# Differential attention and routed feed-forward: the low half of k by a TensorE product and a ScalarE copy

### Which function is being tuned?

```python
q1 = heads(q1_w, hs); q2 = heads(q2_w, hs)      # heads(w, d): x @ w, split in 16 heads of 8
k1 = heads(k1_w, hs); k2 = heads(k2_w, hs)
att1 = softmax(where(causal, einsum('bhqd,bhkd->bhqk', q1, k1) * scale, -inf))
att2 = softmax(where(causal, einsum('bhqd,bhkd->bhqk', q2, k2) * scale, -inf))
y = einsum('bhqk,bhkd->bhqd', att1 - lam * att2, v)
x = layernorm(x + headnorm(y) @ c_w)            # then the feed-forward layer and its norm
```

### What was edited?

The low half of k is made as that of q: after the high half has been copied, TensorE adds its product with minus the identity onto `n_bank`, and ScalarE copies what is left into `part_lo[1]`. For batch i+1 both stand in slot 6, TensorE's product behind the slot's scores and ahead of the transposes of x, ScalarE's copy behind the slot's exponential and ahead of the copies of x1 and x. VectorE's subtraction goes. One semaphore becomes two.

```diff
-            def low_q(n):
-                act.wait_ge(part_left, n + 1)
-                nc.scalar.activation(part_lo[0][:], y_bank, ACT.Copy).then_inc(q_part_done, 1)
+            def low_part(n, j):
+                act.wait_ge((q_part_left, k_part_left)[j], n + 1)
+                nc.scalar.activation(part_lo[j][:], (y_bank, n_bank)[j], ACT.Copy
+                                     ).then_inc((q_part_done, k_part_done)[j], 1)
...
                     if s == 5 and live(i + 1):
                         high_part(i + 1, 1)
-                        low_q(i + 1)
+                        low_part(i + 1, 0)
+                    if s == 6 and live(i + 1):
+                        low_part(i + 1, 1)
...
-            def low_k(n):
-                dve.wait_ge(part_hi_done, 2 * n + 2)
-                nc.vector.tensor_sub(part_lo[1][:], n_bank, part_hi[1][:]).then_inc(k_part_done, 1)
...
                 for s in range(SLOTS):
-                    if s == 6 and live(i + 1):
-                        low_k(i + 1)
...
-            def take_high(n):
-
-                pe.wait_ge(part_hi_done, 2 * n + 1)
-                mm(y_bank, minus_ident[:], part_hi[0][:], start=False, stop=True, skip_group_check=True
-                   ).then_inc(part_left, 1)
+            def take_high(n, j):
+
+                pe.wait_ge(part_hi_done, 2 * n + j + 1)
+                mm((y_bank, n_bank)[j], minus_ident[:], part_hi[j][:], start=False, stop=True, skip_group_check=True
+                   ).then_inc((q_part_left, k_part_left)[j], 1)
...
                     if s == 5 and live(i + 1):
                         project(i + 1, 1)
-                        take_high(i + 1)
+                        take_high(i + 1, 0)
+                    if s == 6 and live(i + 1):
+                        take_high(i + 1, 1)
```

More of the change, by code:

```diff
@@ L329, in attention @@
     part_hi_done = sem("part_hi_done")
-    part_left = sem("part_left")
+    q_part_left = sem("q_part_left")
+    k_part_left = sem("k_part_left")
     q_part_done = sem("q_part_done")
@@ L682, in _ @@
             high_part(0, 1)
-            low_q(0)
+            low_part(0, 0)
+            low_part(0, 1)
             high_x(1)
@@ L870, in _ @@
             split_values()
-            low_k(0)
             low_x(1)
@@ L1129, in _ @@
             project(0, 1)
-            take_high(0)
+            take_high(0, 0)
+            take_high(0, 1)
             turn_x(1)
```

### What does the profiler show before the change?

How to read it: one execution, slowest core, us unless ns; L and a number is a source line. 1 busy time by engine, 2 the same in 40 slices (tenths; PEclk the granted TensorE clock), 3 DMA queues, 4 the chain that set the end, 5 groups by cost and what they waited for, 6 DMA issues and landing times. The chain is left out here.

```text
span 1394.2 us, 31271 instructions
## 1 busy us (share of the span) xinstructions
PE 1214.3 (87%) x10633; PEld 811.8 (58%) x10633; DVE 1047.4 (75%) x2377; ACT 963.4 (69%) x1516; POOL 902.7 (65%) x1447
## 2 busy tenths in 40 slices
PE   4899999999999989999999999833899999999873
PEld 3545655655555655565565565422677777777642
DVE  4678878978977977987987987424666666666897
ACT  1367777877776776777777776512688888888776
POOL 1156675688688687788778778663235555555576
PEclk9699999999999999999999998856899999999997
DMA  4222332232333233133233221013636666663453
GB/s 144 93 74 86 111 110 75 101 133 77 124 110 107 79 126 116 64 132 114 95 110 130 71 83 57 19 41 102 231 135 217 230 227 230 230 228 107 143 159 102
DMA packets 112230, 171.51 MB, mean 123 GB/s; under 512 B 13157, under 2 KB 61207, under 8 KB 106954
## 3 DMA queue, kind: packets, MB, share of 16 engines
q1 hardware_dynamic: 100554, 149.42, 31.4%
q0 software_dynamic: 9088, 16.94, 3.6%
q10 hardware_dynamic: 2432, 3.15, 0.6%
HBM read 78.83 MB, written 38.97 MB: 84 GB/s over the span
## 5 line engine op out<-in xcount | busy, mean ns | idle before, releaser
L815 DVE TENSOR_REDUCE maxima<-pair 128x2 f32<-128x512 f32 (+1 forms) x768 | 492.7, 683 | 132.0 <-PE pair L1023 130.7
L648 ACT ACTIVATE probs<-pair 128x1024 f32<-128x1024 f32 x384 | 392.9, 1023 | 93.2 <-PE pair L1012 89.8
L509 POOL TENSOR_SCALAR_AFFINE_SELECT probs<-probs 128x512 f32<-128x512 f32 (+1 forms) x384 | 300.9, 793 | 186.6 <-ACT probs L648 184.4
L1004 PE MATMUL pair<-k_stack,q_stack 31*128 31x256 f32 (+1 forms) x2048 | 221.3, 312 | 68.1 <-ACT probs L648 40.4
L1004 PEld LDWEIGHTS pair<-k_stack,q_stack 31*128 31x128 f32 x2048 | 152.5, 190 | 174.6 <-DVE maxima L815 120.4
L1421 POOL DMA_INDIRECT y_dram<-y_row,xin x156 | 154.4, 990 | 153.0 <-DVE y_row L1567 112.9
L1602 DVE TENSOR_TENSOR h_lo<-h,h_hi 128x512 fp32r<-128x512 f32 x220 | 165.5, 756 | 85.5 <-ACT h_hi L1484 85.5
L1012 PE MATMUL pair<-q_stack,k_stack 32*128 32x128 f32 (+1 forms) x2048 | 220.2, 313 | 3.9 <-ACT probs L648 3.8
L1063 PE MATMUL pair<-probs,v_aug 128*32 128x512 f32 (+1 forms) x2048 | 200.0, 510 | 0.0
L1023 PE MATMUL pair<-causal,ident_bf 128*128 128x256 bf16 (+1 forms) x768 | 183.9, 322 | 0.0
L632 ACT ACTIVATE y_sb<-pair 128x512 f32<-128x512 f32 x128 | 76.6, 598 | 114.4 <-PE pair L1063 114.4
(11 more groups left out here) (209 smaller groups left out, 2392.7 us busy)
## 6 DMA issues: line engine op xcount, KB each, us to landing
w_block<-w_dram SPq DMA_DIRECT2D x39, 1024.0 KB, 5.0
q_stack<-part_hi SPq DMA_DIRECT2D x64, 256.0 KB, 2.7
k_stack<-part_hi SPq DMA_DIRECT2D x64, 256.0 KB, 2.9
xin<-xs_dram SPq DMA_DIRECT2D x39, 260.0 KB, 4.7
q_stack<-part_lo SPq DMA_DIRECT2D x32, 256.0 KB, 2.9
k_stack<-part_lo SPq DMA_DIRECT2D x32, 256.0 KB, 3.3
w_block<-y_dram SPq DMA_DIRECT2D x16, 512.0 KB, 4.4
w_dram<-fw_hi SPq DMA_DIRECT2D x9, 512.0 KB, 3.2
```

What stands on the lines that cost most here:

```text
L509: nc.gpsimd.affine_select(out=v, in_=v, compare_op=ALU.is_ge, fill=0.0, base=0, pattern=[[0, v.shape[1]], [1, P]], channel_multiplier=-1). ...
L648: nc.scalar.activation(probs[s // 6][:, s % 6].rearrange("p b q -> p (b q)"), exp_pair[:].rearrange("p b q -> p (b q)"), ACT.Exp, scale=SC ...
L815: nc.vector.reduce_max(dst, src, AX.X).then_inc(max_done, 1)
L1004: mm(max_bank[(c + b) % 3][:, a * w:(a + 1) * w], q[r, g, at:at + P], k[r, g, m * T:m * T + w], start=(a == 0), stop=False, skip_group_che ...
```

### What were the times without the change?

| | |
|---|---|
| time, median of 3 runs | 1395.39 us (1394.59 to 1397.1) |
| the profiled execution | 1396.14 us, its span 1394.2 us |
| TensorE matmul (PE) busy | 1214.3 us, 87% of the span |
| VectorE (DVE) busy | 1047.4 us, 75% |
| ScalarE (ACT) busy | 963.4 us, 69% |
| GpSimd (POOL) busy | 902.7 us, 65% |
| between 400 and 700 us (attention), 300 us | PE 277.89, DVE 250.03, ACT 219.76, POOL 238.40 us busy; granted TensorE clock 0.98 |
| VectorE subtraction for k's low half (L799) | 32 times, median 692 ns |
| ScalarE copy of q's low half (L609) | 32 times, median 599 ns |
| TensorE product of minus the high half of q (L959) | 32 times, median 397 ns |

### What happened to the run time?

The edit saved 0.71% of the run time.

| | before | after |
|---|---|---|
| time, median | 1395.32 us (6 runs, 1394.33 to 1397.1) | 1384.78 us (6 runs, 1383.7 to 1387.33) |
| ratio, 95% interval | | 0.9929 (0.9914 to 0.9943) |
| profiled execution, its span | 1396.14 us, 1394.2 us | 1387.33 us, 1385.6 us |

A forecast was written before the change was run, and what follows sets the result against it. TensorE was taken as the attention stage's fullest engine, held up by waits for exponential and maximum banks. Terms of -0.1 to +0.1 us for each of 32 batches gave -3 to +3 us, so 1395 us, no change; range 1387 to 1402 us.

The forecast's parts named there:

- TensorE's product is hidden: Slot 6, behind its scores: the added 0.39 us product falls in a 0.55 us TensorE wait that ends with the exponential.
- VectorE's lead is eaten by ScalarE's delay: Slots 6 and 7: the copy delays x's high half to about 573.57, so x's low half moves only 0.0 to 0.1 us.
- Perhaps 0.1 us: Slots 6 and 7: gain from dropping VectorE's subtraction in batches where routing work has made VectorE late.
- the sum: Whole kernel: -0.1 to +0.1 us for each of 32 batches, -3 to +3 us in all, feed-forward stage untouched.
- The rival named for faster: VectorE's freed 0.69 us counts in routing batches and partly in others: 32 x 0.2 us, 1389 us; faster had chance 0.32.

### Why was the prediction wrong?

In this part a step is one round of the attention stage's pipeline, about 26 us, a slot is a twelfth of it, and the undisturbed steps are the 19 (steps 4 to 14 and 19 to 26) that ran at full clock before and after.

**The main cause of the outcome** is the 0.69 us of VectorE that each step no longer spends ahead of slot 6's maxima. With VectorE's subtraction cut down to 8 columns and nothing added elsewhere the kernel took 1387.14 us beside 1396.41 us (ratio 0.9934), nearly the whole effect of the change (0.9929). Every kernel with that time freed gained 7 to 11 us; two that kept the subtraction in 31 or all 32 batches gained 3 to 4 us. With the change in place and VectorE's time taken again by another reading of a PSUM bank it took 1404.95 us, but that reading made the plain steps 0.44 us longer than they were with the subtraction, so it shows the direction and not the size. The forecast was 1395 us, no change, with 1387 as the lowest; the kernel takes 1384.78 us.

**TensorE's product is hidden: right.** It fell in the idle time before slot 7's scores, which went from 0.55 to 0.38 us. The 19 undisturbed steps took 492.85 us with it and 492.75 us without it, VectorE freed in both.

**VectorE's lead is eaten by ScalarE's delay: right for the plain step.** Steps without routing work took 25.93 us before and 25.95 us after. VectorE alone gives 0.21 to 0.25 us there, since the low half of x starts sooner behind slot 6's exponential (1.86 instead of 2.07 us). ScalarE's copy takes this back: the low half of x then waits 0.17 us for ScalarE's high half and starts 2.10 us behind the exponential. The forecast had the high half 0.48 us later, and it came 0.48 us later.

**"Perhaps 0.1 us" in batches with routing work: too small.** The eight undisturbed steps with such work became 0.15 to 0.45 us shorter (26.91 to 26.59 us in step 12); the other eleven hardly changed.

**The step that failed is the sum, "between -0.1 and +0.1 us for each of 32 batches, the feed-forward stage untouched".** It took the balance of one step at full clock, VectorE's lead less ScalarE's delay, for the whole kernel. In the undisturbed steps the balance was as forecast: 1.62 us in 19 steps, 0.085 us each, some 2.6 us in 31. The whole kernel gained 10.5 us. In its place the runs showed that VectorE's lead is worth 9.3 us in the time (6.4 to 12.0 by the interval of the ratio), and that ScalarE's copy doesn't eat most of it: with the subtraction gone and the copy in place, but no product, the kernel took 1388.26 us beside 1395.28 us, 7.0 us less (ratio 0.9947, interval 0.9932 to 0.9961).

Where the gain beyond the undisturbed steps comes from stays open. The two profiles differ by 8.6 us: 4.07 us before step 4, 1.62 us in the undisturbed steps, 1.42 us in the other steps and 1.49 us behind the last exponential. The last of these is inside the 3.1 us by which the stretch behind the last exponential differed among ten kernels with the same code there (488.8 to 491.9 us). Of the first, 2.87 us lie before the first exponential, and 1.4 and 1.7 us of that appeared as well in two kernels whose first batch was that of the kernel before. The sum had no term for TensorE's clock, but the profiles don't show that the clock is the missing term: steps 1 to 31 had 41.0 us at 1.2 GHz before and 40.2 us after. Stretches at 1.2 GHz moved between steps, with 1 to 2 us each: before had them in steps 2 and 15, where after had none, and after had one in step 27, where before had none; both had them in steps 1, 18 and 31. In the nine profiles other than the one with a subtraction of constants, 17 of the 24 idle times of TensorE of over 1 us in steps 1 to 31 were followed within 4 us by time at 1.2 GHz, 7 were not, and an idle time of 0.93 us was.

**The rival named for faster, VectorE's time counting in all batches, 1389 us,** had the right cause, and faster was given 0.32. Its 0.2 us a step is what VectorE's relief alone gives (0.21 to 0.25 us); the changed kernel's steps gain 0.085 us. So its number came nearer than the forecast partly by luck.

**What stays open.** VectorE's relief alone is mostly accounted for: 0.25 us a step is an estimate of 7.7 us in 31 steps, of 9.3 measured. The whole change isn't: ScalarE's copy takes 0.21 us a step back at full clock, some 6.5 us in 31, and the time doesn't rise by as much; no run shows why. A further 3 to 4 us moved in two kernels whose steady steps had hardly changed (the change in batch 0 alone 0.9981, the two transposes of x issued three times over in the kernel before 0.9971); so a part of the 10.5 us of this size may belong to no single term. Whether TensorE's product helps wasn't resolved (0.9923 with it, 0.9934 without it).

### What carries over to other kernels?

Where several engines go round in one loop, ask of an instruction what starts behind it on its own engine, not only whether the fullest engine waits for it: 0.69 us of VectorE beside a TensorE that was 87% busy was worth 9 us in 1395. Don't multiply one quiet step by the number of steps; here the steps in which VectorE had other work as well gained 0.15 to 0.45 us and the plain ones nothing. Compare steps at full clock with steps at full clock, and don't build on where the clock fell in one profile each: the stretches moved from step to step. And put work back in an experiment with operands in the same memories, or it measures something else.

### What did the runs show of the hardware?

- A VectorE subtraction of 128x512 with both operands in SBUF took 684 to 749 ns in 23 of 31 cases, 19 of them beside one GpSimd instruction that was in work and ended within 0.21 us. In the other 8 it took 1875 to 4017 ns, while GpSimd read and wrote SBUF without a pause; it was held through several GpSimd instructions, not one. With one operand in PSUM it took 680 to 693 ns in 32 of 32 cases, 27 of them beside GpSimd instructions. The Trainium skill, page "SBUF — State Buffer", section "Who interferes with whom", says that a VectorE instruction with two SBUF inputs contends with a GpSimd instruction that reads SBUF, and that one input from SBUF does not; the trace agrees with the first in those 8 cases and with the second in all 32.
- An idle time of 2.27 us of TensorE was followed by a granted clock of 0.50, in a step of 31.84 us that took 26.16 us without the added subtraction.
- Idle times of TensorE ahead of the same transposes and of nearly the same length didn't have the same effect on the clock: 1.28 us was followed by a mean clock of 0.58 in one step of the kernel before, 1.26 us by 1.00 in another.
- More work on TensorE in the kernel before, its fullest engine, didn't make it slower: it took 1391.33 us beside 1395.3 us. As a change in batch 0 alone gave 1392.1 us, the 4 us can't be put down to that work.
